# A dilated neighbourhood attention: where keys, values and products live, and which engine sums them

**Profile.** The page is one execution under the profiler, slowest core; times in us unless marked ns, Lnnn a source line. Parts: engine busy times, 40 slices in busy tenths (PEclk is TensorE's granted clock), DMA queues, the critical chain, the costliest instruction groups (busy, mean ns, idle before and its releaser), DMA issues.

```text
span 963.1 us, 18777 instructions
## 1 busy us (share of the span) xinstructions
PE 731.6 (76%) x5822; PEld 623.2 (65%) x5823; DVE 472.7 (49%) x1007; ACT 284.9 (30%) x812; POOL 451.4 (47%) x823
## 2 busy tenths in 40 slices
PE   2899999999846999999814622553585499999990
PEld 1777888888635999999813410121275499999990
DVE  7124464566455333333265079999264633333324
ACT  3323454545311333333312300000121133333330
POOL 5853343410214666666433243884221366666641
PEclk9665999999957999999957755977775699999996
DMA  6582564652931111111030496000393011111115
GB/s 210 140 206 72 123 154 110 161 124 54 365 136 32 45 49 45 47 53 48 27 131 27 137 215 112 0 22 23 106 369 125 28 45 47 49 48 49 48 32 197
DMA packets 66119, 96.58 MB, mean 100 GB/s; under 512 B 29182, under 2 KB 50514, under 8 KB 66070
## 3 DMA queue, kind: packets, MB, share of 16 engines
q1 hardware_dynamic: 47318, 61.79, 22.8%
q0 software_dynamic: 18752, 34.15, 11.9%
HBM read 65.61 MB, written 31.52 MB: 101 GB/s over the span
## 4 chain that ended last, share of the span: by engine, by line
PE 60%; DVE 24%; issue 5%; POOL 4%; DMA 3%; ACT 2%; SPq 1%; DVEq 0%; POOLq 0%; ACTq 0%
PE ps L1366 13%; PE ps L1374 10%; PE ps L1378 6%; DVE rt L1639 5%; PE ps L736 4%; PE ps L718 3%; PE ps L762 3%; DVE x_sb L1315 2%; DVE arena L1632 2%; DVE xn L1632 2%; PE ps L375 2%; DVE xn L296 2%; PE ps L746 2%; PE ps L1357 2%; PE ps L1699 2%
## 5 line engine op out<-in xcount | busy, mean ns | idle before, releaser
L1406 ACT ACTIVATE arena<-ps,b1s 128x128 f32<-128x128 f32 x468 | 129.5, 375 | 264.7 <-PE ps L1378 177.4
L1366 PE MATMUL ps<-arena 128*128 x936 | 165.4, 327 | 1.5 <-DVE rt L1282 1.5
L1366 PEld LDWEIGHTS ps<-arena 128*128 128x128 f32 x936 | 150.3, 190 | 2.4 <-issue 2.1
L1374 PE MATMUL ps<-xnT 128*128 128x128 f32 x936 | 120.1, 279 | 4.3 <-DVE xnT L1275 4.3
L1374 PEld LDWEIGHTS ps<-xnT 128*128 128x128 f32 x936 | 116.8, 195 | 5.5 <-DVE xnT L1275 5.5
L1420 POOL TENSOR_TENSOR credit<-credit 1x1 f32<-1x1 f32 x306 | 57.5, 188 | 78.6 <-DVE rt L1282 34.3
L1709 PE MATMUL ps<-xnT,cst 128*128 128x512 f32 (+3 forms) x88 | 44.6, 639 | 65.0 <-POOL xnT L1591 65.0
L598 DVE TENSOR_REDUCE rt<-ps 98x2 f32<-98x392 f32 x96 | 52.8, 561 | 77.8 <-PE ps L762 77.8
L1591 POOL TENSOR_TENSOR xnT<-arena,rt 128x1024 f32<-128x1024 f32 (+3 forms) x21 | 66.4, 3186 | 48.3 <-DVE rt L1666 36.7
L1428 POOL DMA_INDIRECT xnT<-xnd,gcur x78 | 79.0, 1012 | 15.9 <-issue 14.7
L1709 PEld LDWEIGHTS ps<-xnT,cst 128*128 128x128 f32 x88 | 16.7, 209 | 93.5 <-POOL xnT L1591 81.1
(11 more groups left out here) (202 smaller groups left out, 1306.7 us busy)
## 6 DMA issues: line engine op xcount, KB each, us to landing
arena<-in_w SPq DMA_DIRECT2D x16, 576.0 KB, 8.2
arena<-in_w1a SPq DMA_DIRECT2D x16, 384.0 KB, 6.4
arena<-yd SPq DMA_DIRECT2D x8, 768.0 KB, 6.7
kk<-kd SPq DMA_DIRECT2D x48, 96.0 KB
qq<-qd SPq DMA_DIRECT2D x16, 264.0 KB
qd<-arena POOLq DMA_DIRECT2D x16, 224.0 KB, 5.5
qq<-qd SPq DMA_DIRECT2D x16, 192.0 KB
arena<-in_w1b SPq DMA_DIRECT2D x16, 192.0 KB, 6.5
```

Of the source, the lines that this page charges most:

```text
L1366: last = mm(ps[:, DOWN, 0:C], hidT[r][:, f, :], w2s[:, e, f, :], start=f == 0, stop=f == FT - 1)
L1374: mm(hidden(r, f), wcura[r][:, f * P:(f + 1) * P], xgT[:, 0, :], start=f < 2, stop=False, skip_group_check=True)
L1406: last = nc.scalar.activation(hidT[r][:, f, :], hidden(r, f), ACT.Gelu, bias=b1s[l][:, bass.ds(e * FT + f, 1)])
```

**Timings so far.**

| what | value |
|---|---|
| time, median of 3 | 969.56 us |
| profiled execution: its own time / span of its trace | 964.97 / 963.1 us |
| busy in the whole span: TensorE, VectorE, ScalarE, GpSimd | 731.6, 472.7, 284.9, 451.4 us |
| mean granted TensorE clock | 0.847 of full |
| VectorE busy between 560 and 680 us | 116.1 of 120 us |
| key products, L1632, VectorE, x27 | 42.1 us |
| channel reductions, L1639, VectorE, x27 | 48.4 us |
| value products, L1591, GpSimd, x21 | 66.4 us |
| softmax of one dilation, VectorE: L1652, L1655, L1661, L1664, L1666 | 1.13, 0.76, 1.13, 0.55, 0.76 us |

**Reference program.**

```python
def _dilate_attention(q, k, v, head_dim, scale, ksz, dil):
    ...
    kp = _unfold(k, ksz, dil).reshape(B, nh, head_dim, kk, L)
    vp = _unfold(v, ksz, dil).reshape(B, nh, head_dim, kk, L)
    attn = jnp.einsum('bncl,bnckl->bnlk', qr, kp) * scale
    attn = jax.nn.softmax(attn, axis=-1)
    out = jnp.einsum('bnlk,bnckl->bnlc', attn, vp)
    ...
for g in range(G):
    qkv = jnp.einsum('oi,bihw->bohw', qkv_w, xg[g])
    qkv = qkv.reshape(nd, 3, B, gd // 3, H, W)
    for i in range(nd):
        outs.append(_dilate_attention(qkv[i, 0], qkv[i, 1], qkv[i, 2], hd, scale, KSZ, DILATIONS[i]))
y = jnp.stack(outs).reshape(B, H, W, C)
return y @ proj_w.T + proj_b
```

**Patch.** Keys, values and queries move to buffers that stand idle since the first attention. ScalarE writes the halo's zeros in them during the first block's routing. Every step of staging has its own place; units are stored as rows of 4 KB, dilation 3 first, by the sync engine's queue (its part) and by GpSimd's (the other two). VectorE writes all 9 products of a dilation to a buffer of their own; TensorE sums them over the 16 channels, by products with the identity that accumulate in PSUM, three neighbours at a time, and ScalarE copies the scores. All value products are VectorE's, with the pixels innermost; for dilations 2 and 1 it also adds one pair of each three. Columns beyond the image's edge are zeroed once. The output projection's bias becomes a row of its weights.

```diff
-        qkvd = dram("qkvd", [SPU * 3 * len(DIL), GRP, HD, PIX])
+        qkvd = dram("qkvd", [3 * len(DIL), HD, SPU, GRP, PIX])
...
+            if l == 0:
+                clear_columns(v)
...
+            if l == 0:
+                clear_edges(act)
...
+        k1, v1, k_edges = [], [], []
         at1 = 0
-        for views in (k1, v1):
-            for d in DIL:
-                views.append(ar(at1, [HD, halo(d), SIDE]))
-                at1 += HD * halo(d) * SIDE
-        halos = at1
-        q1 = [ar(at1 + i * HD * QPIX, [HD, QR, SIDE]) for i in range(3)]
-        at1 += 3 * HD * QPIX
-        stage = ar(at1, [SLOTS1, 2, PIX], KC)
-        acc = [ar(at1 + i * QPIX * HD, [QPIX * HD]) for i in range(3)]
-
-        prod = [xn[:, :, :, :].rearrange("p u t c -> p (u t c)")[:, 0:HD * QPIX], ar(at1 + SLOTS1 * BT, [HD * QPIX]),
-                xt_(2 * HD * QPIX, [HD * QPIX]), xt_(3 * HD * QPIX, [HD * QPIX])]
+        for d in DIL:
+            n = HD * halo(d) * SIDE
+            for views, home in ((k1, kk), (v1, qq)):
+                rows_ = home[:, at1:at1 + n].rearrange("p (c y x) -> p c y x", c=HD, x=SIDE)
+                views.append(rows_.bitcast(F32))
+                k_edges += [rows_[0:32, :, 0:d, :], rows_[96:P, :, QR + d:QR + 2 * d, :]]
+            at1 += n
+        q_home = [pk[:, :, :].rearrange("p h n -> p (h n)").bitcast(F32)[:, k * HD * QPIX:(k + 1) * HD * QPIX] for k in range(2)]
+        q_home.append(xn[:, :, :, :].rearrange("p u t c -> p (u t c)")[:, 0:HD * QPIX])
+        q1 = [home.rearrange("p (c y x) -> p c y x", c=HD, x=SIDE) for home in q_home]
+
+        stage = ar(0, [QKV_UNITS, GRP * PIX], KC)
+        prod = ar(QKV_UNITS * GRP * PIX, [NN, HD, QPIX])
+        term = [ar(k * HD * QPIX, [HD, QPIX]) for k in range(TERMS)]
+        second_term = ar(TERMS * HD * QPIX, [HD, QPIX])
+        acc = [ar((TERMS + 1 + i) * HD * QPIX, [QPIX * HD]) for i in range(3)]
...
+        SCORES, SUMS = ((6, 7), (0, 1), (4, 5)), (2, 6, 0)
...
+        def store_qkv(eng, phase):
+
+            for unit, lo, hi, row in units_of(phase):
+                eng.wait_ge(s_("qkv_staged"), 2 * unit + 2)
+                to = qkvd[lo // SPU, :, lo % SPU:lo % SPU + hi - lo].rearrange("c b g x -> b c (g x)")
+                eng.dma_start(to, stage[row * HD:(row + hi - lo) * HD, unit]).then_inc(s_(f"qkv_out{phase}"), 16)
...
+        def clear_edges(act):
+
+            zero = CST["lt"][:, 0:1]
+            for edge in k_edges:
+                parts = edge.shape[0]
+                nc.scalar.activation(edge, zero[0:parts].unsqueeze(2).unsqueeze(3).broadcast_to(list(edge.shape)), ACT.Copy)\
+                    .then_inc(s_("edges_clear"), 1)
+
+        def clear_columns(v):
+
+            rows_ = prod.rearrange("p n c (y x) -> p n (c y) x", x=SIDE)
+            d = max(DIL)
+            nc.vector.memset(rows_[:, 3:6, :, 0:d], 0.0)
+            nc.vector.memset(rows_[:, 6:9, :, SIDE - d:SIDE], 0.0)
...
+            store_qkv(sp, 0)
+            sp.wait_ge(s_("edges_clear"), len(k_edges))
+            sp.wait_ge(s_("qkv_out0"), 16 * STORES[0])
+            load_qkv(sp, 2, 1)
+            load_qkv(sp, 2, 2)
+            for i in (1, 0):
+                sp.wait_ge(s_(f"qkv_out{position(i)}"), 16 * STORES[position(i)])
+                for t in range(3):
+                    load_qkv(sp, i, t)
...
+            pool.wait_ge(s_("edges_clear"), len(k_edges))
+            pool.wait_ge(s_("qkv_out0"), 16 * STORES[0])
+            load_qkv(pool, 2, 0)
+            store_qkv(pool, 1)
+            store_qkv(pool, 2)
...
+            def products(i, col):
+                pos = position(i)
+                if col == 0:
+                    v.wait_ge(s_(f"q_in{i}"), 4 * 16)
+                    v.wait_ge(s_(f"k_in{i}"), 4 * 16)
+                if pos:
+                    v.wait_ge(s_("qk_sum"), 3 * (pos - 1) + col + 1)
+                x0, w = columns(DIL[i], NEIGH[3 * col][1])
+                for n in range(3 * col, 3 * col + 3):
+                    last = vec.tensor_tensor(in_columns(prod[:, n], i, n), q1[i][:, :, :, x0:x0 + w], shifted(k1, i, n), ALU.mult)
+                last.then_inc(s_("qk_prod"), 1)
...
+            def value_product(i, n, to):
+                x0, w = columns(DIL[i], NEIGH[n][1])
+                weight = sc[i][:, n * QPIX:(n + 1) * QPIX].rearrange("p (y x) -> p y x", x=SIDE)[:, :, x0:x0 + w]
+                return vec.tensor_tensor(in_columns(to, i, n), shifted(v1, i, n),
+                                         weight.unsqueeze(1).broadcast_to([P, HD, QR, w]), ALU.mult)
+
+            made, pairs = [0], [0]
+
+            def next_term():
+
+                m = made[0]
+                made[0] += 1
+                if m >= TERMS:
+                    v.wait_ge(s_("pv_sum"), m - TERMS + 1)
+                return term[m % TERMS]
+
+            def values(i):
+                v.wait_ge(s_(f"v_in{i}"), 4 * 16)
+                if position(i) == 0:
+                    for phase in range(3):
+                        v.wait_ge(s_(f"qkv_out{phase}"), 16 * STORES[phase])
+                    for n in range(NN):
+                        value_product(i, n, next_term()).then_inc(s_("pv_term"), 1)
+                    return
+                for col in range(3):
+                    a_ = next_term()
+                    if pairs[0]:
+                        v.wait_ge(s_("pv_term"), made[0] - 2)
+                    value_product(i, 3 * col, a_)
+                    value_product(i, 3 * col + 1, second_term).then_inc(s_("pair"), 1)
+                    pairs[0] += 1
+                    v.wait_ge(s_("pair"), pairs[0])
+                    vec.tensor_tensor(in_columns(a_, i, 3 * col), in_columns(a_, i, 3 * col), in_columns(second_term, i, 3 * col),
+                                      ALU.add).then_inc(s_("pv_term"), 1)
+                    value_product(i, 3 * col + 2, next_term()).then_inc(s_("pv_term"), 1)
...
+            for i in (2, 1):
+                for col in range(3):
+                    products(i, col)
+            scores(2)
+            products(0, 0)
+            weights(2)
+            values(2)
+            products(0, 1)
+            products(0, 2)
+            scores(1)
+            weights(1)
+            values(1)
+            scores(0)
+            weights(0)
+            values(0)
...
+            def channel_sums(i):
+                pos = position(i)
+                if pos == 2:
+                    pe.wait_ge(s_("qkv_staged"), 2 * QKV_UNITS)
+                for col in range(3):
+                    pe.wait_ge(s_("qk_prod"), 3 * pos + col + 1)
+                    to = ps[:, SCORES[pos][col // 2], col % 2 * 3 * QPIX:(col % 2 + 1) * 3 * QPIX]
+                    for c in range(HD):
+                        last = mm(to.rearrange("p (n x) -> p n x", n=3), ident, prod[:, 3 * col:3 * col + 3, c, :],
+                                  start=c == 0, stop=c == HD - 1)
+                    last.then_inc(s_("qk_sum"), 1)
+
+            made = [0]
+
+            def neighbour_sums(i):
+                pos = position(i)
+                terms = [n // 3 for n in range(NN)] if pos == 0 else [n // 2 for n in range(6)]
+                for k, col in enumerate(terms):
+                    m = made[0]
+                    made[0] += 1
+                    pe.wait_ge(s_("pv_term"), m + 1)
+                    x0, w = columns(DIL[i], NEIGH[3 * col][1])
+                    for half in range(2):
+                        cs = slice(half * HD // 2, (half + 1) * HD // 2)
+                        src = term[m % TERMS][:, cs].rearrange("p c (y x) -> p (c y) x", x=SIDE)[:, :, x0:x0 + w]
+                        dst = ps[:, SUMS[pos] + half, :].rearrange("p (r x) -> p r x", x=SIDE)[:, :, x0:x0 + w]
+                        last = mm(dst, ident, src, start=k == 0, stop=k == len(terms) - 1, skip_group_check=True)
+                    last.then_inc(s_("pv_sum"), 1)
+
+            channel_sums(2)
+            channel_sums(1)
+            neighbour_sums(2)
+            channel_sums(0)
+            neighbour_sums(1)
+            neighbour_sums(0)
...
+            def copy_scores(i):
+                pos = position(i)
+                for bank, cols, count in ((SCORES[pos][0], slice(0, 6 * QPIX), 2), (SCORES[pos][1], slice(6 * QPIX, NN * QPIX), 3)):
+                    act.wait_ge(s_("qk_sum"), 3 * pos + count)
+                    last = nc.scalar.activation(sc[i][:, cols], ps[:, bank, 0:cols.stop - cols.start], ACT.Copy)
+                last.then_inc(s_("sc_copied"), 1)
+
+            def exponentials(i):
+                act.wait_ge(s_("sc_ready"), position(i) + 1)
                 nc.scalar.activation(sc[i], sc[i], ACT.Exp, scale=HD ** -0.5).then_inc(s_("ex_ready"), 1)
-                if i:
-                    value_sums(act, i - 1)
-            value_sums(act, 2)
+
+            def value_sums(i):
+                pos = position(i)
+                act.wait_ge(s_("pv_sum"), (9, 15, 21)[pos])
```

(227 more changed lines are left out.)

**Forecast.** VectorE was taken to bound the rewritten stretch, busy 116 of 120 us, with TensorE the longer side afterwards. Savings of 28 (stretch) + 12 (earlier start) - 2 (small losses) = 38 us, of 969.6, gave 931 us, range 910 to 952.

**Outcome.** The edit saved 4.4% of the run time.

The changed kernel takes 927.62 us, the median of 4 runs (924.91 to 931.5), the kernel before 970.74 us on the same chip: a ratio of 0.9555, 95% interval 0.9511 to 0.96. The profiled execution of after has a span of 924.4 us, 38.7 us less than before's 963.1; the profiled execution of before, 964.97 us, was one of its shortest, so the spans differ by less than the medians.

The account below looks back on a forecast made before the run.

Parts of the forecast that it names:

- Start of the stage, 12 us earlier: Staging before the first product: dilation 3's loads issue near 536 us rather than 548, so the first product starts about 12 us earlier.
- VectorE's work, 83 us: VectorE after the change: 54 products at about 1.16 us (63 us), six pair sums (7 us), three softmaxes at 4.4 us.
- TensorE's work, 85 us: TensorE after the change: channel sums of nine columns 47 us, 21 neighbour sums 38 us, in sequence.
- TensorE as the longer side, 98 us from first product to last sum: First product to last sum: TensorE's 85 us, its start one column after VectorE, and waits for last products and keys.
- Copy, store and reload: After the last sum: 10 us, making 108 us instead of 136 from first product to first transpose, 28 us saved.
- The low clock as the way to lose: TensorE at low clock throughout: 85 us becomes about 170, time near 1005 us; slower by over 1% had chance 0.02.
- 2 us were allowed: Small losses on the other engines, put at 2 us and subtracted from the saving.

**Why the prediction held, and where its steps missed.**

**The main cause** of the gain of 43 us is that the 27 reductions over channels left VectorE, the engine whose work set the length of the stage: it was busy 118 of the 127 us from the first product to the last sum. With the reductions alone put back on VectorE the kernel took 966.86 us, against 927.62 with them on TensorE and 969.27 before (13 runs; 970.74 in the 4 beside the changed kernel's): 39 of the 42 to 43 us. The share holds for taking this part out last; the channel sums alone were not moved in the kernel before. With them on TensorE and 18 of 27 value products left to GpSimd the kernel took 938.09 us, so most of the gain does not need GpSimd's products moved too. The forecast of 931 us (range 910 to 952) held, and its middle was 3.4 us high.

**Start of the stage, 12 us earlier: missed.** The forecast had dilation 3's loads issued near 536 us. They were issued at 543.6. From the start of staging to the first product took 32.7 us (521.36 to 554.06), before it 35.3 (523.21 to 558.55): 2.6 us gained, not 12. The staging was no longer held up, its eighth step ended at 528.5 us, but the six stores in rows of 4 KB ended at 49 GB/s and a DMA share of 0.12, about what two busy engines of 16 would give, and the last landed 15 us after its issue, at 543.5. What failed is that the stores would be done some 5 us after the eighth staging step: the rows had been thought of, not how many engines a store uses. Cutting the same rows into 24 stores of 16 rows each, over two queues, landed them by 531.7 us, brought the first product 21.5 us after the start of staging, and the time to 921.1 us from 927.62. That run changed the outer dimension, the size of a store and the number of issuing queues together. On either queue its stores of outer dimension 16 landed in 2.4 to 2.6 us at the median, and the last of the next stores, of small outer dimension and on GpSimd's queue, still took over 12 us in both kernels, so the outer dimension is likelier than the number of queues; it is not shown apart from the size. The Trainium skill, "DMA: Bandwidth & Descriptors", section "Why a DMA increments its semaphore by 16 and not by 1", states that a transfer runs on the largest number of engines up to 16 that divides the slowest dimension of both sides, the lowest-numbered ones on the hardware queues. By that rule stores with outer dimensions 6, 2, 4, 4, 2 and 6 all load the first two engines; the trace agrees, with the share of 0.12 at the end, though it does not name the engines.

**VectorE's work, 83 us: about right.** Key products took 28.8 us, value products 29.4, pair sums 7.0, softmaxes 13: 78 us. The step was to price every product at 1.16 us, its time with GpSimd idle; in the changed kernel it was 1.15 us. With the value products of two dilations back on GpSimd, VectorE's products of 960 elements took 2.77 us each beside them, GpSimd's of 1,024 elements 3.22 us instead of 2.35, and the time rose to 938.09 us. So putting all products on one engine, with the order of TensorE's sums that goes with it, was worth 10 us beside the channel sums on TensorE, though GpSimd did 21 of them before in parallel. The Trainium skill, "SBUF — State Buffer", section "Who interferes with whom", states that a VectorE instruction with two SBUF inputs contends with a GpSimd instruction that reads SBUF, and that a reduction never does. The traces agree on the first: in the kernel before, key products of 1,024 elements took 1.23 us with no product on GpSimd and up to 3.51 us beside its products. On the second they differ a little: there reductions of 1,024 elements took 1.89 to 2.25 us beside GpSimd's products and 1.85 us with it idle. Both as the timeline of the kernel before has them:

```profile
558.55 1.23 DVE L1632 TENSOR_TENSOR xn<-arena 128x1024 f32<-128x1024 f32 x1 [37.59 <-DMA arena<-qkvd]
...
569.88 1.85 DVE L1639 TENSOR_REDUCE rt<-xn 128x64 f32<-128x1024 f32 x1
...
628.85 7.00 POOL L1591 TENSOR_TENSOR xnT<-arena,rt 128x1024 f32<-128x1024 f32 x2 [6.31 <-DVE rt L1666]
629.95 3.51 DVE L1632 TENSOR_TENSOR arena<-arena 128x1024 f32<-128x1024 f32 x1
...
633.38 2.25 DVE L1639 TENSOR_REDUCE rt<-xn 128x64 f32<-128x1024 f32 x1
```

**TensorE's work, 85 us: right.** Channel passes took 49.3 us (forecast 47; the first ran mostly at the low level, the granted clock being 0.58 from 558 to 562 us) and neighbour sums 34.4 (forecast 38).

**TensorE as the longer side, 98 us from first product to last sum: 91.6; right in size, only half right in path.** TensorE was indeed busy 83 of 92 us, but it held the chain only from 577 to 606 us. Up to 573 us the stores and loads of dilation 2's keys held it, and from 609 to 642 us the last two softmaxes and their values, in turn on VectorE, with TensorE waiting up to 1.9 us for a term. The forecast allowed 13 us for waits, and 8.7 were measured. Copy, store and reload took 9.9 us, forecast 10.

**The low clock as the way to lose: did not come.** The clock was 0.96 from 554 to 646 us and 1.00 from 562 on, with TensorE busy nine tenths of the time; before it was 0.75, with TensorE busy 50 of 127 us. Two figures of that step were off: the price of the low clock, 3.59 against 1.88 us for four passes called the same, has 512 columns in the first and 480 in the second, and 85 us more on TensorE would by the forecast's own terms end at 931 + 85 = 1,016 us, not 1,005.

**That the middle came so close is in part luck.** The start gave 9 us less than forecast; the stretch after it, first product to first transpose, gave 34.4 us (135.9 to 101.5) where 28 were forecast: 37.0 together for 40. The two misses hang together. With dilation 3's stores spread, the first product came 21.5 us after the start of staging, forecast 23.3, and the stretch behind it then took 108.1 us, where the forecast has 108: VectorE waited 13.90 us for dilation 2's keys instead of 10.18, and TensorE's clock was down to 0.70 from 566 to 570 us after a gap. So the late start hid a part of that wait. Behind the first transpose nothing was lost (268.7 us of span before, 268.8 after), where 2 us were allowed. Staging also began 1.9 us earlier in after's trace, but over the four kernels with the same work ahead it began anywhere from 517.8 to 524.0, so this is not put down to the change.

**What to carry to other kernels.**

When one engine is busy over 90% of a stage and another 40%, move to the idle one the work that it can take in a different form, here sums over channels as products with the identity, and price both engines' new sums and the order in which they wait for each other. Where VectorE sets the time, be wary of splitting two-input products over VectorE and GpSimd: here both slowed. Before counting a transfer at the full rate, look at its DMA share: six stores with outer dimensions of 2 to 6 ended at a share of 0.12, and cutting them into 24 pieces of 16 rows over two queues gave 6.5 us more.

**What the runs showed of the hardware that was not expected.**

- Twenty-four stores of 64 KB with an outer dimension of 16, on two queues, landed in 2.4 to 2.6 us at the median; of six stores of 128 to 384 KB with an outer dimension of 2 to 6, the same bytes in the same rows of 4 KB on one queue, the last needed 15.01 us.
- Two-input products side by side on VectorE and GpSimd cost both: VectorE's of 960 elements went from 1.15 to 2.77 us, GpSimd's of 1,024 elements from 2.35 to 3.22 us.
- After idling, TensorE ran its next passes partly at 1.2 GHz: 96 passes took 18.62 us after a gap of 4.8 us, with a granted clock of 0.70 around their start, and 15.87 us where the gap was 1.6 us.
